# A segment softmax inside a graph network: selection matrices moved in time, scans chained, three PSUM buffers instead of two

**Profile.** One profiled execution on the slowest core, in us unless ns is written; L12 is line 12 of the kernel. 1 busy time (PEld: TensorE's weight loads), 2 busy tenths in 40 slices (PEclk: granted clock), 3 DMA queues, 4 the chain that ended last, 5 costly groups with the idle time before them and its releaser, 6 DMA issues. The chain is left out here.

```text
span 5886.7 us, 90032 instructions
## 1 busy us (share of the span) xinstructions
PE 4431.2 (75%) x15674; PEld 2855.0 (48%) x15674; DVE 4502.7 (76%) x10491; ACT 2474.0 (42%) x5619; POOL 4020.0 (68%) x3908
## 2 busy tenths in 40 slices
PE   9978788887778877289999979966666666666662
PEld 5555555555555554266666644434334343433341
DVE  7969999999999987778888879955555555555557
ACT  2233443433434333277777747732222222222223
POOL 0057777777777776488888835567777777777772
PEclk9988888888888888699999989977777777777776
DMA  7779999999999998077777723355555566555654
GB/s 243 234 233 318 317 317 315 320 307 311 314 309 318 315 328 273 0 237 238 238 234 237 237 77 102 97 153 166 165 163 165 165 166 165 164 165 163 165 165 140
DMA packets 616263, 1286.12 MB, mean 218 GB/s; under 512 B 97960, under 2 KB 199816, under 8 KB 615390
## 3 DMA queue, kind: packets, MB, share of 16 engines
q0 software_dynamic: 199136, 621.61, 35.8%
q1 hardware_dynamic: 345405, 541.38, 27.9%
q10 hardware_dynamic: 71170, 117.38, 6.6%
HBM read 989.96 MB, written 290.03 MB: 217 GB/s over the span
## 5 line engine op out<-in xcount | busy, mean ns | idle before, releaser
L1678 POOL DMA_INDIRECT t_rows<-xj_rows,other x1540 | 1471.5, 956 | 485.5 <-issue 456.9
L1793 PE MATMUL ps_xsum<-t_rows,t_att 128*128 x3328 | 1243.1, 528 | 698.3 <-DVE t_att L1746 698.2
L1793 PEld LDWEIGHTS ps_xsum<-t_rows,t_att 128*128 128x128 f32 x3328 | 754.5, 253 | 1187.9 <-issue 887.7
L1746 DVE SCALAR_TENSOR_TENSOR t_att<-iota,local,t_att 128x128 f32<-128x128 f32 x1664 | 578.9, 348 | 914.2 <-ACT t_att L1712 909.7
L1712 ACT ACTIVATE t_att<-t_att,t_rows 128x128 f32<-128x128 f32 x1664 | 531.2, 389 | 1398.3 <-SPq L1659 1385.9
L943 PE MATMUL ps_q<-node_tab,hot 128*128 x3328 | 1061.8, 474 | 1.1 <-DVE s_prod L914 0.6
L804 POOL DMA_INDIRECT s_rows<-kv_rows,other x782 | 744.9, 953 | 261.3 <-issue 225.3
L804 POOL DMA_INDIRECT s_rows<-vk_rows,other x782 | 743.7, 951 | 238.7 <-issue 238.7
L1295 PE MATMUL ps_sum<-a_terms,a_hot 128*128 x3328 | 830.7, 393 | 70.2 <-DVE node_tab L1273 44.5
L943 PEld LDWEIGHTS ps_q<-node_tab,hot 128*128 128x128 f32 x3328 | 735.6, 232 | 275.2 <-DVE s_prod L914 109.0
L1223 POOL TENSOR_TENSOR a_terms<-a_terms,score 128x1040 f32<-128x1040 f32 x391 | 748.6, 1929 | 141.0 <-DMA a_terms<-v_edges 127.8
(11 more groups left out here) (272 smaller groups left out, 4218.2 us busy)
## 6 DMA issues: line engine op xcount, KB each, us to landing
v_edges<-s_rows SPq DMA_DIRECT2D x782, 260.0 KB, 4.3
a_terms<-v_edges SPq DMA_DIRECT2D x391, 520.0 KB, 4.3
t_att<-a_rows ACTq DMA_DIRECT2D x416, 256.0 KB, 3.4
t_rows<-xj_rows SPq DMA_DIRECT2D x3072, 1.0 KB
kv_rows<-kv_out SPq DMA_DIRECT2D x97, 260.0 KB, 2.2
vk_rows<-kv_out SPq DMA_DIRECT2D x194, 130.0 KB, 2.2
t_rows<-xj_rows,other POOLq DMA_INDIRECT x1540
n_v<-kv_rows SPq DMA_DIRECT2D x97, 130.0 KB, 2.7
```

The lines of the kernel that those rows point to most:

```text
L1678: pool.indirect_dma_start(out=rows[:, at:at + XW], out_offset=None, in_=t["xj_rows"], in_offset=bass.IndirectOffsetOnAxis(ap=t["other1"][: ...
L1746: dve.scalar_tensor_tensor(w, t["iota"][:, :], t["local1"][:, g * U + k:g * U + k + 1], w, ALU.is_equal, ALU.mult)\
L1793: nc.tensor.matmul(ps_sum[g % 4][:, k, :], att[g % ATT_RING][:, k, :], xj[k], start=True, stop=True)\
```

**Timings so far.**

- time, median of 3 runs: 5890.64 us (5889.65 to 5892.05)
- the profiled execution: its time, its span: 5888.46 us, 5886.7 us
- busy share of the span: PE, DVE, ACT, POOL: 75%, 76%, 42%, 68%
- the last `edge_scores` pass of VectorE ends: at 2337.8 us of the span
- first product of `aggregate` begins: at 2511.3 us
- DMA from 2337 to 2497 us: 0 to 1 GB/s
- TensorE granted clock, 2416 to 2468 us / 2475 to 2497 us: 0.50 / 1.00 of full speed
- mean granted TensorE clock over the span: 0.843

**Reference program.**

```python
scores = jnp.einsum('ehd,ehd->eh', Q[dst], mod_k) / D ** 0.5
seg_max = jax.ops.segment_max(scores, dst, num_segments=N)
ex = jnp.exp(scores - seg_max[dst])
denom = jax.ops.segment_sum(ex, dst, num_segments=N)
w = ex / denom[dst]
agg = jax.ops.segment_sum(w[:, :, None] * V[src], dst, num_segments=N)
```

**Patch.**

- The 0/1 matrices for both members of a pair are no longer made in the table after `carry_turned`. Those of the first member go into the memory of `other0` (the row numbers of the gathers, no longer used) from the start of the stage; those of the second into the last quarter of `score`, once TensorE has turned all scores.
- The validity mask is no longer made by two VectorE passes: ScalarE takes |loc - 63.5|, VectorE compares it with 64 and multiplies by the penalty in one pass.
- The backward scan reads the forward scan's result instead of the scores, so its result is the node's maximum. The carried maxima are put into that result, `y` stays as it is, and the two saves and two restorations of edge columns go.
- One VectorE pass a chunk (maximum with a floor, less `y`) instead of two; ScalarE's exponential has scale -1.
- Three PSUM buffers `ps_y` instead of two, in the first transposes and in the last products.
- The zeroing is shared out anew.

```diff
-        of_tile = tab[:, 3 * W + S:3 * W + 3 * S].rearrange("q (k c e) -> q k c e", k=2, e=P)
+        of_tile = [by_edge(t["other0"][:, :].bitcast(fp32)), by_edge(score[:, 3 * S:4 * S])]
-        ps_y = [ctx.enter_context(nc.psum_tensor(f"ps_y{u}", [P, H, P], fp32)) for u in range(2)]
+        ps_y = [ctx.enter_context(nc.psum_tensor(f"ps_y{u}", [P, H, P], fp32)) for u in range(3)]
...
             for c in range(C):
-                if c >= 2:
-                    pe.wait_ge(y_copied, c - 1)
+                if c >= 3:
+                    pe.wait_ge(y_copied, c - 2)
...
-                    last = nc.tensor.transpose(ps_y[c % 2][:, h, :], s[:, h, :], ident[:, :])
+                    last = nc.tensor.transpose(ps_y[c % 3][:, h, :], s[:, h, :], ident[:, :])
...
-                        last = nc.tensor.matmul(ps_y[(c - 1) % 2][:, h, :], numer[c % 2][:, h, :], of_tile[:, 1, c, :], start=False, stop=(h == H - 1))
-                if c >= 2:
-                    pe.wait_ge(w_copied, c - 1)
+                        last = nc.tensor.matmul(ps_y[(c - 1) % 3][:, h, :], numer[c % 2][:, h, :], of_tile[1][:, c, :], start=False, stop=(h == H - 1))
+                if c >= 3:
+                    pe.wait_ge(w_copied, c - 2)
                 for h in range(H):
-                    last = nc.tensor.matmul(ps_y[c % 2][:, h, :], numer[c % 2][:, h, :], of_tile[:, 0, c, :], start=(h == 0), stop=(c == C - 1 and h == H - 1))
+                    last = nc.tensor.matmul(ps_y[c % 3][:, h, :], numer[c % 2][:, h, :], of_tile[0][:, c, :], start=(h == 0), stop=(c == C - 1 and h == H - 1))
...
         @block.gpsimd
         def _(pool):
-            pool.wait_ge(carry_turned, 1)
-            for c in range(C):
-                for k in range(2):
-                    nc.gpsimd.tensor_scalar(of_tile[:, k, c, :], t["iota"][:, :], t["tile_cols"][:, k, c:c + 1], None, ALU.is_equal).then_inc(tiles_told, 1)
+            for k in range(2):
+                if k:
+                    pool.wait_ge(y_turned, C)
+                for c in range(C):
+                    nc.gpsimd.tensor_scalar(of_tile[k][:, c, :], t["iota"][:, :], t["tile_cols"][:, k, c:c + 1], None, ALU.is_equal).then_inc(tiles_told, 1)
             for c in range(C):
                 cols = slice(c * P * H, (c + 1) * P * H)
                 pool.wait_ge(less_max, c + 1)
-                if c == 0:
-                    nc.gpsimd.memset(loc, 0.0)
-                    nc.gpsimd.memset(tab[:, 3 * W + 3 * S:], 0.0)
+                nc.gpsimd.memset(y[:, cols], 0.0)
                 nc.gpsimd.memset(fwd[:, cols], 0.0)
-                nc.gpsimd.memset(bwd[:, cols], 0.0)
-                if c:
-                    pool.wait_ge(w_turned, c)
-                    nc.gpsimd.memset(of_tile[:, :, c - 1, :], 0.0)
-            pool.wait_ge(w_turned, C)
-            nc.gpsimd.memset(of_tile[:, :, C - 1, :], 0.0)
+            nc.gpsimd.memset(tab[:, 3 * W:], 0.0)
...
             act.wait_ge(loc_turned, 1)
+            act.wait_ge(middle_set, 1)
             nc.scalar.copy(loc, ps_rows[:, 0:S]).then_inc(loc_copied, 1)
+            nc.scalar.activation(pen, ps_rows[:, 0:S], ACT.Abs, bias=middle[:, 0:1]).then_inc(far_ready, 1)
...
-                    nc.scalar.activation(numer[c % 2][:, :, :], by_head(y)[:, c, :, :], ACT.Exp).then_inc(numer_ready, 1)
+                    nc.scalar.activation(numer[c % 2][:, :, :], by_head(bwd)[:, c, :, :], ACT.Exp, scale=-1.0).then_inc(numer_ready, 1)
...
-            step(dve.tensor_scalar(valid, loc, 0.0, None, ALU.is_ge))
-            step(dve.scalar_tensor_tensor(valid, loc, float(P - 1), valid, ALU.is_le, ALU.mult))
-            step(dve.tensor_scalar(pen, valid, 1.0, -LOWEST, ALU.subtract, ALU.mult))
+            dve.wait_ge(far_ready, 1)
+            step(dve.tensor_scalar(pen, pen, 0.5 * P, LOWEST, ALU.is_gt, ALU.mult))
...
-            step(dve.tensor_tensor_scan(bwd[:, ::-1], restart[:, W:0:-1], y[:, ::-1], LOWEST, ALU.add, ALU.max))
+            step(dve.tensor_tensor_scan(bwd[:, ::-1], restart[:, W:0:-1], fwd[:, ::-1], LOWEST, ALU.add, ALU.max))
...
             for k, edge in ((0, 0), (1, P - 1)):
-                step(dve.tensor_copy(ends[:, k, :, :], by_head(y)[:, :, :, edge]))
-                step(dve.tensor_tensor(by_head(y)[:, :, :, edge], by_head(y)[:, :, :, edge], ps_carry[:, k, :, :], ALU.max))
-            step(dve.tensor_tensor_scan(fwd, restart[:, 0:W], y, LOWEST, ALU.add, ALU.max))
-            step(dve.tensor_tensor_scan(bwd[:, ::-1], restart[:, W:0:-1], y[:, ::-1], LOWEST, ALU.add, ALU.max))
-            for k, edge in ((0, 0), (1, P - 1)):
-                step(dve.tensor_copy(by_head(y)[:, :, :, edge], ends[:, k, :, :]))
-            for c in range(C + 1):
-                if c < C:
-                    cols = slice(c * P * H, (c + 1) * P * H)
-                    dve.scalar_tensor_tensor(fwd[:, cols], fwd[:, cols], LOWEST / 2, bwd[:, cols], ALU.max, ALU.max).then_inc(maxed, 1)
-                if c:
-                    cols = slice((c - 1) * P * H, c * P * H)
-                    dve.wait_ge(maxed, c)
-                    dve.tensor_tensor(y[:, cols], y[:, cols], fwd[:, cols], ALU.subtract).then_inc(less_max, 1)
+                step(dve.tensor_tensor(by_head(bwd)[:, :, :, edge], by_head(bwd)[:, :, :, edge], ps_carry[:, k, :, :], ALU.max))
+            step(dve.tensor_tensor_scan(fwd, restart[:, 0:W], bwd, LOWEST, ALU.add, ALU.max))
+            step(dve.tensor_tensor_scan(bwd[:, ::-1], restart[:, W:0:-1], fwd[:, ::-1], LOWEST, ALU.add, ALU.max))
+            for c in range(C):
+                cols = slice(c * P * H, (c + 1) * P * H)
+                dve.scalar_tensor_tensor(bwd[:, cols], bwd[:, cols], LOWEST / 2, y[:, cols], ALU.max, ALU.subtract).then_inc(less_max, 1)
             for c in range(C):
                 dve.wait_ge(numer_ready, c + 1)
-                dve.memset(y[:, c * P * H:(c + 1) * P * H], 0.0).then_inc(emptied, 1)
+                dve.memset(bwd[:, c * P * H:(c + 1) * P * H], 0.0).then_inc(emptied, 1)
```

More of the change, by code:

```diff
@@ L1006, in softmax_numerators @@
         nodes_ready, nodes_turned, nodes_copied = sem("nodes_ready"), sem("nodes_turned"), sem("nodes_copied")
-        reach_ready, pens_ready, maxed, emptied = sem("reach_ready"), sem("pens_ready"), sem("maxed"), sem("emptied")
+        reach_ready, pens_ready, emptied, far_ready = sem("reach_ready"), sem("pens_ready"), sem("emptied"), sem("loc_far_ready")
         less_max, numer_ready, w_turned, w_copied, tiles_told = (sem(n) for n in ("less_max", "numer_ready", "w_turned", "w_copied", "tiles_told"))
+        middle, middle_set = sb("s_middle", [P, 1]), sem("s_middle_set")
         dve_step, differs_ready, restart_ready = sem("dve_step4"), sem("differs_ready"), sem("restart_ready")
@@ L1100, in _ @@
                         act.wait_ge(w_turned, c - 1)
-                    nc.scalar.activation(numer[c % 2][:, :, :], by_head(y)[:, c, :, :], ACT.Exp).then_inc(numer_ready, 1)
+                    nc.scalar.activation(numer[c % 2][:, :, :], by_head(bwd)[:, c, :, :], ACT.Exp, scale=-1.0).then_inc(numer_ready, 1)
                 if c >= 2:
                     act.wait_ge(w_turned, min(c, C))
-                    nc.scalar.copy(score[:, (c - 2) * P * H:(c - 1) * P * H].rearrange("p (s h) -> p h s", h=H), ps_y[c % 2][:, :, :])\
+                    nc.scalar.copy(score[:, (c - 2) * P * H:(c - 1) * P * H].rearrange("p (s h) -> p h s", h=H), ps_y[(c - 2) % 3][:, :, :])\
                         .then_inc(w_copied, 1)
@@ L1110, in _ @@
             step = Serial(dve, dve_step)
+            dve.memset(middle[:, :], -0.5 * (P - 1)).then_inc(middle_set, 1)
             dve.wait_ge(loc_copied, 1)
@@ L1114, in _ @@
             dve.tensor_tensor(differs[:, :, 1:P], other[:, :, 1:P], other[:, :, 0:P - 1], ALU.not_equal).then_inc(differs_ready, 1)
-            step(dve.tensor_scalar(valid, loc, 0.0, None, ALU.is_ge))
-            step(dve.scalar_tensor_tensor(valid, loc, float(P - 1), valid, ALU.is_le, ALU.mult))
-            step(dve.tensor_scalar(pen, valid, 1.0, -LOWEST, ALU.subtract, ALU.mult))
+            dve.wait_ge(far_ready, 1)
+            step(dve.tensor_scalar(pen, pen, 0.5 * P, LOWEST, ALU.is_gt, ALU.mult))
             for c in range(C):
                 dve.wait_ge(y_turned, c + 1)
-                dve.tensor_tensor(by_head(y)[:, c, :, :], ps_y[c % 2][:, :, :], by_edge(pen)[:, c:c + 1, :].broadcast_to([P, H, P]), ALU.add)\
+                dve.tensor_tensor(by_head(y)[:, c, :, :], ps_y[c % 3][:, :, :], by_edge(pen)[:, c:c + 1, :].broadcast_to([P, H, P]), ALU.add)\
                     .then_inc(y_copied, 1)
@@ L1126, in _ @@
                 at = by_edge(loc)[:, :, edge:edge + 1].broadcast_to(shape)
-                step(dve.tensor_scalar(ends[:, k, :, :], at, none, None, ALU.add))
-                step(dve.tensor_tensor(ends[:, k, :, :], ends[:, k, :, :], by_edge(valid)[:, :, edge:edge + 1].broadcast_to(shape), ALU.mult))
```

(3 more changed lines are left out.)

**Outcome.** Faster: a run takes 0.54% less time than it did.

The changed kernel takes 5856.05 us (median of 4 runs, 5851.56 to 5864.97) against 5890.16 us for the kernel before in the same comparison (4 runs): a ratio of 0.9946, 95% interval 0.9933 to 0.9960, 34.1 us less. The forecast was 5862 us, 5854 to 5869. The profiled execution of the changed kernel took 5859.33 us; its span is 5857.4 us, 29.3 us shorter than before's.

What follows compares the result with a forecast made beforehand. The softmax stage was taken as a strict chain, bound by VectorE, then GpSimd's matrices, then TensorE with buffer waits. First product 25.3 us earlier plus 3.3 us from the third buffer gave 28.6 us less: 5862 us, range 5854 to 5869.

Steps and rivals of the forecast that it cites:

- TensorE no longer waits for GpSimd's selection matrices: Softmax stage: matrices fit GpSimd's earlier idle time; with VectorE's shorter chain, TensorE's first product comes 25.3 us earlier, at 2442.8.
- The mask passes and the edge columns: VectorE's chain before the last scans' end: loses mask passes of 1.02 + 1.89 us and about 0.5 us of column copies.
- The third PSUM buffer: Evictions: saves about 1 of 2.1 us idle; last loop: 0.30 us off about 11 chunks, 3.3 us.
- The backward scan's other input and the moved zeroing cost nothing: Softmax stage: the backward scan's changed input and the moved zeroing were to add no time on the path.
- GpSimd's early work slows VectorE's passes: Rival, softmax stage: GpSimd slows VectorE's passes beside it, 0.3% added, about 5908 us; slower by over 0.2% given 0.01.
- The later stages move up unchanged: Stages after softmax: should start earlier at unchanged pace; the rival had a long later stage keep a worse pace.

**Why the prediction was right, and where its terms were off.**

The forecast was 28.6 us less (5862 us); measured were 34.1 and, in a second comparison, 36.6 us less. The direction, the mechanism and the range held, with both medians (5856.1 and 5855.2 us) near the range's lower end of 5854. "The stage" below is the softmax stage from the end of VectorE's last pass over the scores to VectorE's first work in the aggregation. It took 163.6 us in the kernel before, and 131.5 and 133.0 us in two traces of the changed kernel, so differences of stages are known no better than to about 1.4 us.

**The main cause: TensorE no longer waits for GpSimd's selection matrices.** Before, the 26 matrices were begun when the carried maxima were turned, 79 us into the stage, and ended 51.5 us later; TensorE's first product waited for them although the last scan had ended 22.5 us earlier. Made at the start of the stage, they are ready 47.8 us before they are needed. With this part alone in the kernel before, the stage shrank from 163.6 to 144.8 us and the kernel took 5870.7 us against 5888.6. With this part alone undone in the changed kernel, the matrices in their new memory but late again, the stage grew from 131.5 to 148.2 us and the kernel took 5876.1 us. So it is worth 17 to 19 of the 32 us; the other parts without it gave 15.4. The forecast put the first product 25.3 us earlier in the stage by this and by VectorE's shorter chain; it came 26.0 us earlier.

**The mask passes and the edge columns: right.** One pass of VectorE beside one of ScalarE, in place of two more VectorE passes, was to save 2.9 us; VectorE's first eviction (the pass that takes a chunk of turned scores out of PSUM) came 8.2 us after the last score instead of 11.0, so 2.8. The column copies were to save 0.5 us ahead of the last scans; they saved 0.5. In all, VectorE's part is worth 7.2 us of the stage (5.8 by the second trace), the difference between the changed kernel and the kernel before with early matrices and three buffers (138.7).

**The third PSUM buffer: the term that was mis-sized.** It was put at 0.30 us for each of 11 chunks, 3.3 us, because TensorE's timeline showed 0.30 us of idle time before one group of four products in a chunk of two groups. Once the clock was full, a chunk fell from 2.35 to 1.85 us, 0.50 us, so 5.5 us over 11 chunks. A group that had to wait started 1.35 us after the one before it, and its own successor 1.00 us after it; unbroken, the two take 1.85 us together. The idle time shown was 0.30 of the 0.50 us lost: it counts from the end of the group before, and an unbroken group starts 0.16 us ahead of that end (0.90 us apart, 1.06 us long). In the first evictions the third buffer was put at about 1 us; they took 8.5 us from first to last (9.3 in the second trace) instead of 10.7, so 1.4 to 2.2. With two buffers put back into the changed kernel the stage was 8.9 us longer (7.4 against the second trace) and the kernel took 5869.0 us; about 1.5 us of that were a lower granted clock in the first two chunks, and not the buffer. The stage gained 3.5 us more than forecast, 0.7 up to the first product and 2.8 behind it, and most of the 3.5 is this term.

**"The backward scan's other input and the moved zeroing cost nothing": right.** All four long scans take 14.0 to 14.1 us in both kernels. GpSimd's last zeroing ends at 2464.1 us, 11 us before the stage does. **"GpSimd's early work slows VectorE's passes": hardly.** Beside the matrices the scan took 14.13 us instead of 14.03, and the short passes between lost about 0.4 us together.

**"The later stages move up unchanged": held as far as can be measured.** In eight traces the span outside the stage lay between 5719.6 and 5729.7 us with no order by kernel. Most of that scatter stands ahead of the stage, in the end of the score stage, 2334.2 to 2343.6 us; what follows the stage took 3382.3 to 3386.8 us, and 3385.3 in the kernel before, 3382.3 and 3385.3 in the changed one. The stage explains 32.1 us in one trace and 30.7 us in the other. What remains of the medians' 34.1 and 36.6 us, 2 to 6 us, is not settled. In the five comparisons of kernels with a part of the change, or with the matrices late, the medians differ from the stage's gain by 0 to 3.7 us the other way (with early matrices alone 17.9 us by medians, 18.8 by the stage; with two buffers 19.6 and 23.2), and single runs of one kernel in those comparisons scatter by 7 to 17 us, so chance ahead of the stage, where the score stage gathers its rows, is the likely source; that is argued and not shown.

**What to carry to other kernels.**

In a stage that only one chain runs through, mark the fixed points and measure between them: 32 us of a 5,890 us kernel can be read to about 1.4 us there, while single runs of the whole scatter by 7 to 17 us. Take a second trace of the same kernel before reading the parts more finely than that. Work that needs nothing from the chain (constants, masks, selection matrices) belongs at its start, and what may keep it from there is often only the memory it is written to; look for a buffer that is dead by then. Price a wait for a buffer by the start-to-start time of the groups, with and without the wait, and not by the idle time that is printed.

**What the runs showed of the hardware that was not expected.**

**A long VectorE scan stops GpSimd.** The 51.5 us of the 26 matrices looked like 2 us each. Windows of the kernel before, first for GpSimd's matrices alone (from:to, length, busy us and instructions, granted clock, DMA share, GB/s), then for all engines (the busy us and instructions of PE, PEld, DVE, ACT and POOL, then the same):

```profile
2418.00:2431.00 13.00, 13.00 (x1) 0.50 0.00 0
2432.00:2445.00 13.00, 13.00 (x1) 0.50 0.00 0
2446.00:2463.00 17.00, 17.00 (x15) 0.50 0.00 0
2463.50:2467.50 4.00, 4.00 (x8) 0.50 0.00 0
```

```profile
2432.00:2445.00 13.00, 0.00 (x0) 0.00 (x0) 13.00 (x1) 0.00 (x0) 13.00 (x1) 0.50 0.00 0
2446.00:2463.00 17.00, 0.00 (x0) 0.00 (x0) 16.96 (x27) 1.26 (x2) 17.00 (x15) 0.50 0.00 0
```

In 13 us inside a scan GpSimd has one instruction under way and ends none; beside VectorE's short passes it makes one in 1.1 us; beside a VectorE that is nearly idle it makes one in 0.58 us (13 in 7.5 us, where the matrices were made after the scans). The instructions of the line, min, median and max ns:

```profile
L1063 POOL TENSOR_SCALAR node_tab<-iota,tile_cols x26: 593/1314/14199, 2416.6 to 2467.5; 128x128 f32<-128x128 f32 x26
```

One took 14.2 us, as long as a scan. Begun only after the last scan, all 26 took 19.5 us. So 26 x 0.6 = 15.5 us was their own work, 28 us of the 51.5 were two scans, and the 8 us left over went beside the short passes. VectorE lost little by it: its scans kept 14.0 us, and its 13 short passes after the last scan took 8.4 to 8.5 us beside the matrices, 7.9 without them. The Trainium skill, "SBUF — State Buffer", section "Who interferes with whom", says that a VectorE instruction with two SBUF inputs contends with a GpSimd instruction that reads SBUF, but not with one that only writes it. The same page of the Trainium skill, section "SBUF: two separate sides", says that the one that starts second is blocked for the whole instruction of the other. This case's traces agree: the scan has two SBUF inputs (`restart` and the table), and GpSimd's zeroing, which reads nothing, keeps its pace beside VectorE's passes with two inputs in the changed kernel:

```profile
L1069 POOL MEMSET node_tab<- x13: 523/524/527, 2447.2 to 2458.4; 128x512 f32 x13
```

The early place doesn't escape this (50.8 us of GpSimd again, one instruction of 15.9 us in the changed kernel), but nobody waits there.

**The loop's first products run on TensorE's lower clock.** Windows of the changed kernel, TensorE alone (busy us and records, granted clock, DMA share, GB/s):

```profile
2440.00:2447.90 7.90, 0.00 (x0) 0.50 0.00 1
2447.90:2451.40 3.50, 3.41 (x17) 0.53 0.00 0
2451.40:2471.00 19.60, 19.60 (x173) 1.00 0.00 1
```

TensorE had had no product for 30 us, and the granted clock was 0.50 of full speed (1.2 of 2.4 GHz). The first two groups of four products start 1.84 and 1.53 us apart, against 0.90 at 1.00. From one execution to the next the rise comes earlier or later: in the second trace of the same kernel three starts are long, and from the loop's first product to the end of the stage it took 27.83 us instead of 27.15. Another 0.8 us of the same kind stands in the evictions at the start of the stage, where the granted clock was 0.78 in one trace and 0.65 in the other. Together these are the 1.4 us by which the stage of one and the same kernel differed.
